# Graph attention on 16 graphs: heads 1 and 2 transposed through one set of transfers, head 0 through VectorE's blocks too

### What is the reference?

```python
support = (inputs @ weight).reshape(b, n, H, D).transpose(0, 2, 1, 3)
f1 = jnp.einsum('bhnd,hd->bhn', support, weight_u[..., 0])[:, :, None, :]
f2 = jnp.einsum('bhnd,hd->bhn', support, weight_v[..., 0])[:, :, :, None]
logits = f1 + f2
w = jnp.where(logits >= 0, logits, NEG_SLOPE * logits)
masked = jnp.einsum('bhik,bkj->bhij', w, adj)
mask = masked != 0
attn = jax.nn.softmax(jnp.where(mask, masked, -jnp.inf), axis=3)
attn = jnp.where(mask, attn, 0.0)
out = jnp.einsum('bhij,bhjd->bhid', attn, support)
out = jnp.tanh(out.transpose(0, 2, 1, 3).reshape(b, n, H * D) + bias + inputs @ proj_w.T + proj_b)
...
x = _layernorm(x + out)
...
h = jnp.clip((q @ k.T) * mask, 0.0, CLAMP_HI) - NEG_PENALTY * (1.0 - mask)
x = _layernorm(x + jax.nn.softmax(h, axis=2) @ v)
```

### What does the change do?

In turns 1 to 14 head 0 goes by VectorE's blocks too: they are put into head 3's transposed buffer, which is free until head 3's first copy, and 16 transfers carry them on. Heads 1 and 2 share one buffer for the blocks and one for the result, in a layout that puts both heads and four block rows side by side; one set of 16 transfers moves both, once head 2's last block is there. A run of contiguous bytes is 4 KB in the pair's transfers and 2 KB in head 0's, where it was 512 B. In turn 15, where head 1 was moved by blocks, no head is now.

```diff
-MOVED = (1, 2)
+MOVED = (0, 1, 2)
+PAIR = (1, 2)
...
-        self.moved = MOVED[:1] if g == GRAPHS - 1 else MOVED if 0 < g < GRAPHS else ()
+        self.moved = MOVED if 0 < g < GRAPHS - 1 else ()
...
-        turned = [sb(f"turned{i}", [P, N // Q, P]) for i in range(2)]
-        probT = [sb(f"probT{i}", [P, NB, N]) for i in range(H + 1)]
+        turned = sb("turned", [P, QS, NB, len(PAIR), P])
+        probT = {h: sb(f"probT{h}", [P, NB, N]) for h in range(H + 1) if h not in PAIR}
+        pairT = sb("pairT", [P, QS, NB, len(PAIR), P])
+        turned_0 = probT[H - 1][:].rearrange("p c (j x) -> p c j x", j=NB)
...
-            def move_blocks(t, h):
-
-                unit = t.moved_unit(h)
-                sp.wait_ge(s_blocks, NB * (unit + 1))
-                if due(t.g):
-                    sp.wait_ge(s_value, t.g)
+            def move_head_0(t):
+
+                sp.wait_ge(s_blocks, t.block_no(FIRST_MOVED + NB))
+                sp.wait_ge(s_value, t.g)
                 sp.nop(nofuse=True)
                 for k, a in itertools.product(range(QS), range(QS)):
                     c = (a + k) % QS
-                    sp.dma_start(probT[h][c * Q:(c + 1) * Q, :, a * P:(a + 1) * P],
-                                 turned[unit % 2][a * Q:(a + 1) * Q, c::QS, :]).then_inc(moves(unit)[0], 16)
+                    sp.dma_start(probT[0][c * Q:(c + 1) * Q, a, :].rearrange("r (j x) -> r j x", j=NB),
+                                 turned_0[a * Q:(a + 1) * Q, c, :, :]).then_inc(s_moved_0, 16)
+
+            def move_pair(t):
+
+                sp.wait_ge(s_blocks, t.block_no(FIRST_MOVED + NB * len(MOVED)))
+                sp.wait_ge(s_value, t.g)
+                sp.nop(nofuse=True)
+                for k, a in itertools.product(range(QS), range(QS)):
+                    c = (a + k) % QS
+                    sp.dma_start(pairT[c * Q:(c + 1) * Q, a, :, :, :],
+                                 turned[a * Q:(a + 1) * Q, c, :, :, :]).then_inc(s_moved_pair, 16)
...
+                if t.moved:
+                    move_head_0(t)
                 if t.next:
                     load_f2(t, 3)
-                if t.heads:
-                    for h in t.moved:
-                        move_blocks(t, h)
+                if t.moved:
+                    move_pair(t)
...
-                        if h in t.before.moved:
-                            probs = probT[h][:, b, :].rearrange("p (a i r) -> p i a r", a=QS, i=NB)
+                        if h in PAIR:
+                            probs = pairT[:, :, b, h - PAIR[0], :].rearrange("p a (i q) -> p i a q", i=NB)
+                        elif h in t.before.moved:
+                            probs = probT[h][:, :, b * P:(b + 1) * P].rearrange("p a (i q) -> p i a q", i=NB)
...
+                    if t.group(s) == H - 1 and t.moved:
+                        act.wait_ge(s_moved_0, moves(t.moved_turns + 1))
...
+                if h == 0 and i == 0:
+                    dve.wait_ge(s_value, t.g)
+                into = turned_0 if h == 0 else turned[:, :, :, h - PAIR[0], :]
+                if h == PAIR[0] and i == 0 and due(t.moved_turns):
+                    dve.wait_ge(s_moved_pair, moves(t.moved_turns))
-                nc.vector.transpose(out=turned[unit % 2][:, :, i * Q:(i + 1) * Q],
-                                    in_=prob[s % RING][:].rearrange("p (k r) -> p k r", r=Q)).then_inc(s_blocks, 1)
+                nc.vector.transpose(out=into[:, :, :, i * Q:(i + 1) * Q],
+                                    in_=prob[s % RING][:].rearrange("p (j c r) -> p c j r", j=NB, c=QS))\
+                    .then_inc(s_blocks, 1)
```

More of the change, by code:

```diff
@@ L131, in __init__ @@
         self.base = before.base + NB * before.dense + H * NB * before.heads if before else 0
-        self.moved = MOVED[:1] if g == GRAPHS - 1 else MOVED if 0 < g < GRAPHS else ()
-        self.moved_base = before.moved_base + len(before.moved) if before else 0
+        self.moved = MOVED if 0 < g < GRAPHS - 1 else ()
+        self.moved_turns = before.moved_turns + bool(before.moved) if before else 0
         self.flip_base = before.flip_base + NB * before.dense + (H * before.heads - len(before.moved)) * NB if before else 0
@@ L159, in block_no @@
     def block_no(self, s):
-        return self.moved_base * NB + s - FIRST_MOVED
-    def moved_unit(self, h):
-        return self.moved_base + h - MOVED[0]
+        return self.moved_turns * len(MOVED) * NB + s - FIRST_MOVED
     def tile(self, s):
@@ L296, in build @@
         s_f2_all = [sem(f"f2_all_loaded{h}") for h in range(H)]
-        s_moved = [sem(f"head{h}_blocks_moved") for h in MOVED]
+        s_moved_0 = sem("head0_blocks_moved")
+        s_moved_pair = sem("heads_1_and_2_blocks_moved")
         s_stored = sem("out_stored")
@@ L361, in loads, with moves @@
             return (graph - parity) * 8 + (16 if parity else 0)
-        def moves(unit):
-            return s_moved[unit % len(MOVED)], 16 * QS * QS * (unit // len(MOVED) + 1)
+        def moves(turns_moved):
+            return 16 * QS * QS * turns_moved
         def rows(dram, graph):
@@ L504, in head_values @@
                 pe.wait_ge(s_probT, t.flip_no(-1) + 1)
-                for h in t.before.moved:
-                    pe.wait_ge(*moves(t.before.moved_unit(h)))
+                if t.before.moved:
+                    pe.wait_ge(s_moved_0, moves(t.moved_turns))
+                    pe.wait_ge(s_moved_pair, moves(t.moved_turns))
                 if due(t.g - 1):
@@ L546, in side_job @@
                 elif place[:4] == "flip":
-                    pe.wait_ge(s_probT, t.flip_no(DENSE + NB - 1) + 1 if not t.heads else t.flip_no(FIRST_MOVED - (2 if place == "flip0" else 1)) + 1)
+                    pe.wait_ge(s_probT, t.flip_base + NB * t.dense - (1 if place == "flip0" and t.heads else 0))
                 if name == "f2":
@@ L665, in copy_flipped @@
                         act.wait_ge(s_value, t.g)
-                nc.scalar.copy(probT[t.group(s)][:, s % NB, :], flip[s % 2][:]).then_inc(s_probT, 1)
+                    if t.group(s) == H - 1 and t.moved:
+                        act.wait_ge(s_moved_0, moves(t.moved_turns + 1))
+                h, i = t.group(s), s % NB
+                if h in PAIR:
+                    op = nc.scalar.copy(pairT[:, :, :, h - PAIR[0], i * Q:(i + 1) * Q].rearrange("p a j q -> p j a q"),
+                                        flip[s % 2][:].rearrange("p (j a q) -> p j a q", j=NB, a=QS))
+                else:
+                    op = nc.scalar.copy(probT[h][:, i, :], flip[s % 2][:])
+                op.then_inc(s_probT, 1)
             def logits(t, graph, p, h, b):
@@ L763, in flip_blocks @@
                 h, i = UNITS[s - s % NB], s % NB
-                unit = t.moved_unit(h)
                 dve.wait_ge(s_exp, t.tile(s) + 1)
-                if i == 0 and due(unit - 1):
-                    dve.wait_ge(*moves(unit - 2))
-                nc.vector.transpose(out=turned[unit % 2][:, :, i * Q:(i + 1) * Q],
-                                    in_=prob[s % RING][:].rearrange("p (k r) -> p k r", r=Q)).then_inc(s_blocks, 1)
+                if h == 0 and i == 0:
[6 more added lines that the diff above has]
+                    .then_inc(s_blocks, 1)
             def mask_dense(t, s):
```

### Where does the old version spend its time?

How to read it: one execution, slowest core, us unless ns; L and a number is a source line. 1 busy time by engine, 2 the same in 40 slices (tenths; PEclk the granted TensorE clock), 3 DMA queues, 4 the chain that set the end, 5 groups by cost and what they waited for, 6 DMA issues and landing times. The chain is left out here.

```text
span 901.3 us, 15631 instructions
## 1 busy us (share of the span) xinstructions
PE 844.3 (94%) x4616; PEld 640.2 (71%) x4616; DVE 666.0 (74%) x1714; ACT 660.7 (73%) x1436; POOL 552.2 (61%) x434
## 2 busy tenths in 40 slices
PE   4999999999999999999999999999999999999975
PEld 2876677686876768768686877868687676867743
DVE  4566959588695868959597796969779695886754
ACT  4877776769777687867869777786977777686643
POOL 3777567575675856567485666757567585757210
PEclk9999999999999999999999999999999999999978
DMA  4222434435435554543535344353543435340200
GB/s 146 46 81 43 108 101 66 124 65 111 99 84 112 77 131 64 95 107 76 120 73 127 78 88 117 74 122 66 117 96 84 108 79 125 55 109 13 59 0 25
DMA packets 130164, 78.18 MB, mean 87 GB/s; under 512 B 10144, under 2 KB 119840, under 8 KB 130080
## 3 DMA queue, kind: packets, MB, share of 16 engines
q1 hardware_dynamic: 129648, 76.59, 37.9%
q10 hardware_dynamic: 432, 0.59, 0.2%
HBM read 41.55 MB, written 5.18 MB: 52 GB/s over the span
## 5 line engine op out<-in xcount | busy, mean ns | idle before, releaser
L472 PE MATMUL score<-adj_r,w_hi 128*128 128x512 f32 x1024 | 309.3, 424 | 3.2 <-DVE w_lo L799 3.1
L986 POOL TENSOR_TENSOR w_lo<-w,w_hi 128x1024 fp32r<-128x1024 f32 x126 | 301.8, 2395 | 10.3
L472 PE MATMUL score<-adj_r,w_lo 128*128 128x512 f32 x1024 | 277.0, 392 | 0.0
L748 DVE TENSOR_SCALAR zero_pen<-score 128x512 bf16<-128x512 f32 x256 | 171.6, 670 | 141.7 <-PE score L472 141.1
L655 ACT ACTIVATE prob<-neg_h,neg_max 128x512 f32<-128x512 f32 x256 | 184.3, 720 | 106.4 <-DVE neg_max L758 104.5
L979 POOL CAST w_hi<-w 128x1024 fp32r<-128x1024 f32 x126 | 131.3, 1042 | 174.7 <-PE score L472 119.3
L472 PEld LDWEIGHTS score<-adj_r,w_hi 128*128 128x128 f32 x1024 | 182.0, 189 | 63.1 <-issue 29.7
L472 PEld LDWEIGHTS score<-adj_r,w_lo 128*128 128x128 f32 x1024 | 192.4, 188 | 43.4
L758 DVE CUSTOM_DVE_ANT_0 neg_h<-score,zero_pen 128x512 f32<-128x512 f32 x256 | 177.1, 692 | 34.2 <-DVE zero_pen L748 0.7
L683 ACT ACTIVATE w<-f_all,f,row_scale 128x512 f32<-128x512 f32 x252 | 198.8, 809 | 0.0
L666 ACT COPY probT<-flip 128x512 f32<-128x512 f32 x204 | 117.1, 574 | 50.9 <-PE flip L497 50.9
(11 more groups left out here) (104 smaller groups left out, 809.9 us busy)
## 6 DMA issues: line engine op xcount, KB each, us to landing
probT<-turned SPq DMA_DIRECT2D x464, 64.0 KB, 2.1
adj_sb<-in_adj SPq DMA_DIRECT2D x15, 1024.0 KB, 6.1
f_all<-f_rows_dram SPq DMA_DIRECT2D x60, 256.0 KB, 8.2
xT_sb<-in_xT SPq DMA_DIRECT2D x16, 256.0 KB, 8.3
x_sb<-in_x SPq DMA_DIRECT2D x16, 256.0 KB, 3.0
out<-out_sb SPq DMA_DIRECT2D x16, 256.0 KB, 2.5
f_rows_dram<-f_rows SPq DMA_DIRECT2D x15, 64.0 KB, 5.4
adj_sb<-in_adj ACTq DMA_DIRECT2D x2, 256.0 KB, 7.1
```

What stands on the lines that cost most here:

```text
L472: mm = nc.tensor.matmul(score[s % RING][:], part[:, b, i * P:(i + 1) * P], adj_r[t.p][:, b, :], start=(part is w_hi[k] and b == 0), stop=( ...
L748: nc.vector.tensor_scalar(zero_pen[s % 2][:], score[s % RING][:], 0.0, -BIG, ALU.is_equal, ALU.mult).then_inc(s_pen, 1)
L986: nc.gpsimd.tensor_tensor(w_lo[h % 2][:, part, :], w[h % 2][:, part, :], w_hi[h % 2][:, part, :].bitcast(F32), ALU.subtract).then_inc(s_lo, 1)
```

### How fast was the old version?

| quantity | value |
|---|---|
| median of 3 runs | 901.39 us (901.12 to 907.25) |
| the profiled execution's own time; its span | 903.06 us; 901.3 us |
| TensorE matmuls busy | 844.3 us, 94% of the span |
| VectorE; ScalarE; GpSimd busy | 666.0 us, 74%; 660.7 us, 73%; 552.2 us, 61% |
| blocks' transfers to their partitions | 464 of 64 KB, median 2.1 us from issue to landing |
| one turn in the middle of the span | 56.9 us, of which matmuls 53.58 us |

### What was predicted before the run?

The prediction took the kernel to be bound by TensorE, busy 94% of the span. From 901.4 us it took 22 for the wait on moved blocks and 10 for the flips, giving 869 us, range 846 to 891.

### What happened to the run time?

New time over old: 1.0061, so slower.

The change made the kernel slightly slower: 910.61 us, median of 12 runs (908.61 to 912.64), against 904.87 us for the kernel before in 12 runs beside them (900.04 to 908.69). The ratio is 1.0061, with a 95% interval of 1.0041 to 1.008. The span of the profiled execution went from 901.3 to 907.0 us.

What follows compares the result with a forecast made beforehand.

Steps and rivals of the forecast that it cites:

- The wait for moved blocks: TensorE, ahead of the four heads' values: one set of 16 transfers removes nearly all of 23.2 us waiting, counted 22 us.
- The strongest way to the other side: Pair's transfers, rate-bound at 100 GB/s: 21 us, TensorE waits 9 us a graph, near 990 us; slower by over 1%: 0.13.
- The worth of the flips: TensorE, head 0: 52 fewer flips, 31 us at most; with VectorE nearly setting the pace, a third counted, 10 us.

### Why was the prediction wrong?

The prediction was 869 us, range 846 to 891: 901.4 less 22 for the wait on moved blocks and less 10 for the flips that TensorE no longer does. Measured were 910.61 us, against 904.87 for the kernel before.

**The main cause.** Moving head 0 to VectorE's blocks cost about 28 us and took back the 22 us that the pair's single set won. With the pair's set alone and head 0 still transposed by TensorE, the kernel took 881.51 us (ratio 0.9755); with both parts of the change it took 910.61 us (1.0061). VectorE's added transposes make the masks late. ScalarE, which works in order, copies the transposed x1 behind an exponential that waits for those masks, and TensorE, ahead by the flips it no longer does, stops about 2.2 us a turn for that copy (28.4 us in 13 stops). In 8 of those 13 turns its granted clock then falls to the lower level. The stop shown adds up: counted from the product of the heads' values (at 492.70 before, 495.12 after), tile 13's masks were done 1.26 us later (527.69 against 524.01), TensorE had its scores done 1.21 us earlier than it went on to q before (527.73 against 526.52), and the slack had been 0.4 us; that makes 2.07 of the 2.16 us. Of the 2.8 us that four added transposes take, 1.26 arrived there.

**The wait for moved blocks: right.** The prediction took 22 us for one set of 16 transfers, issued from the last transpose on at 0.65 us each. The kernel with that part alone was 21.9 us faster than the kernel before beside it (903.42). The set was issued in 10.03 us, and the wait of 23.2 us went to nothing. That the sum fits to 0.1 us is partly luck: two turns of the kernel with the pair alone were 2.1 us longer than the rest for another reason, and the kernel before had lost 1.8 us to one stop at q and 1.7 us to the slow clock of one turn, neither of which the sum had counted.

**The strongest way to the other side, a transfer rate of 100 GB/s: didn't happen.** The pair's 2 MB were issued in 10.03 us, about 209 GB/s, twice the rate, in the same time for each transfer. Leaving head 0's own transfers out changed nothing (909.30 us against 910.61), so neither their traffic nor their issuing was the cause.

**The worth of the flips: the step that failed.** The prediction gave 10 us for TensorE's relief. It set 2.8 us of transposes a graph against the 2.77 of 27 us in which VectorE idled in the kernel before (510 to 537 us), expected VectorE nearly to set the pace, and so left the flips a third of their 31 us. Measured was a loss of 28 us in place of a gain of 10. The idle time was no room: with head 0 moved VectorE was busy for 24.23 us again between the same times, and two of its four added transposes a turn come ahead of that stretch, 7.8 and 12.7 us into a turn of which it begins at 17.3. The rest are short gaps between dependent instructions. A mask's second step began 0.13 us after the end of the first, on which it waits, once in some 2.03 us, and VectorE in the kernel before was busy for 3.74 of 4 us, again and again:

```profile
524.00:528.00 4.00, 4.00 (x17) 2.98 (x16) 3.74 (x9) 3.52 (x7) 2.98 (x6) 1.00 0.52 115
528.00:532.00 4.00, 4.00 (x18) 2.95 (x17) 3.74 (x9) 3.81 (x9) 3.24 (x2) 1.00 0.47 107
```

```profile
524.64 0.65 DVE L748 TENSOR_SCALAR zero_pen<-score 128x512 bf16<-128x512 f32 x1
525.42 0.69 DVE L758 CUSTOM_DVE_ANT_0 neg_h<-score,zero_pen 128x512 f32<-128x512 f32 x1
```

VectorE had nothing left to give there, and TensorE, busy at 100% in the profile, was only just in step with it: the copied x1 was ready 0.4 us before q. Taking 1.4 us of flips from TensorE's turn (51.39 us busy with the pair alone, 50.0 with head 0 moved and full clock) brought it early to a point that VectorE's masks release, and VectorE's added time made that point later. For that stop and for the slow clock behind it the prediction had no term.

The flips' worth itself, 0.60 us each and 31 us at most, was mis-sized too. The bar of a tile's four flips overlaps what follows it; in the kernel before the next matmul began 0.35 to 0.44 us after the flip, as here:

```profile
511.37 0.60 PE L497 MATMUL flip<-ident,prob 128*128 128x128 f32 x4
511.72 1.17 PE L472 MATMUL score<-adj_r,w_hi 128*128 128x512 f32 x4
```

Four tiles a turn were worth the 1.4 us above, about 20 us in 14 turns.

That VectorE's time is what counts there was shown last. With the row-sum instructions put behind the masks, the kernel took 889.92 us with all of head 0's transposes and 872.07 us with a quarter of them (three quarters of head 0's blocks left out): 17.9 us for 23 us of VectorE's time. Before that move the same relief had won only 8 us (902.33 against 910.61): a row-sum instruction of VectorE that took 0.21 us with all the transposes took 1.14 with a quarter of them, until GpSimd's subtraction beside it ended.

**The account of the 28.6 us** between the spans with the pair alone (878.4) and with head 0 moved as well (907.0): turn 1 took 52.43 instead of 47.04 us, 5.4 more. The 13 turns behind it took 22.7 more: some 2.4 us of stops in each, 2.2 of them at q (31 us) and 1.6 us of slow clock in eight (13 us), less 1.4 us of TensorE's work in each (18 us) and 4 us by which two turns of the pair alone were long. In turn 1 VectorE's first transpose waited 8.27 us, since head 3's buffer is read by the values until then and they come two slots later in that turn; the row-sum instruction took 2.18 us there as well. No run isolates the 8.27 us.

**What a better place brings.** Copying x1 one slot earlier (889.41 us) or the row sums one slot later (889.92 us) gave back about 20 us each with everything computed. Both stayed 8 us above the pair's set alone.

### What carries over to other kernels?

An engine that is busy for 94% of a stretch with regular short gaps can be full, as VectorE was here. Test it by looking at 2 to 4 us windows for a figure that repeats, before its idle time is counted as room for more work. When two engines run in step, moving work from one to the other moves the stop to the first place where the relieved engine needs something behind the burdened one in a third engine's order; look for that place, and how much slack it had, by the end of the producer and the start of the consumer. When a change has two parts that pay on different engines, cost them apart: here one was worth 22 us and the other cost 28.

### What did the runs show of the hardware?

A VectorE instruction on four columns took up to 2.4 us beside one of GpSimd. The row-sum comparison (128x4, source and result in SBUF) takes 0.17 us when free, but whenever it came while GpSimd's subtraction of 128x1024 ran, it ended about 0.03 us after that. In the kernel before it slipped in, 0.1 us or less ahead of the subtraction, in every turn but the first, where none ran beside it. In the kernel with the pair alone it came too late twice, and those two turns took 53.5 us instead of 51.4:

```profile
400.14 2.39 POOL L1004 TENSOR_TENSOR w_lo<-w,w_hi 128x1024 fp32r<-128x1024 f32 x1
...
400.27 2.29 DVE L954 TENSOR_SCALAR row_zero<-rowsum 128x4 f32<-128x4 f32 x1
```

The Trainium skill, in "SBUF — State Buffer", section "Who interferes with whom", says that such a VectorE instruction can take a port pair that it shares with GpSimd, and that whoever issues later is blocked for the whole of the other's instruction. By that rule, the trace agrees, with an end 0.03 us behind GpSimd's. The masks' first step, which reads the scores from PSUM, kept its usual 0.65 us beside the same subtraction (522.62 in the kernel before, where the subtraction ran from 521.65 to 524.05); that PSUM is the reason is not tested.

Whether the clock fell behind a stop of TensorE is not told by the stop's length alone. It fell behind 8 of the 13 stops at q in the kernel after (2.1 to 2.3 us), behind 7 of 13 with a quarter of head 0's transposes (1.9 us), and behind none of 13 with all transposes and the row sums moved (1.7 to 1.9 us). In the kernel before it fell behind one of the 14 waits for moved blocks (1.2 to 2.2 us), one of 2.04 us. The Trainium skill, in "TensorE: Matmul & The Clock Gate", section "HAM oscillation — how this bites in real kernels", describes a kernel whose TensorE waits for transfers once a loop, for some 3 to 5 us, and starts each time at the lower clock. The trace agrees in part: the clock fell here too, but behind shorter stops, and in 8 turns of 13 and not in each.

Longer runs did not make the transfers cheaper a byte for the DMA engines. Their share was 0.45 at 102 GB/s with runs of 512 B (481 to 490 us of the kernel before) and 0.91 at 207 GB/s with 4 KB (482 to 495 us of the kernel after). The gain came from issuing half as many transfers, at 0.63 us each where it had been 0.64 to 0.68.
